# Cross attention in a decoder kernel: value products in halves at odd heads, the other TensorE blocks at even heads

### What is the reference?

```python
q_in = query.transpose(0, 2, 1)          # query = x, key = value = ctx; 16 heads of 8 features
q = _split_heads(jnp.einsum('bsf,of->bso', q_in, Wq) + bq)
k = _split_heads(jnp.einsum('bsf,of->bso', k_in, Wk) + bk)
v = _split_heads(jnp.einsum('bsf,of->bso', v_in, Wv) + bv)
scores = jnp.einsum('bhqd,bhkd->bhqk', q, k) * scale
attn = jax.nn.softmax(scores, axis=-1)
out = jnp.einsum('bhqk,bhkd->bhqd', attn, v)
out = out.transpose(0, 2, 1, 3).reshape(b, -1, NUM_FEATURES)
out = jnp.einsum('bsf,of->bso', out, Wo) + bo
return out.transpose(0, 2, 1)            # then x = layernorm(x + this)
```

### What does the change do?

`attend` now does one half of the context rows (one `c`) for four heads and is called at every odd head: eight calls a batch instead of four. The turning back of the result is cut in two (heads 6 and 8), and the other blocks move to even heads: v of the batch before (0), maxima (2), the output (10, 12), q and k (14). ScalarE's copies and VectorE's `natural` and row sums move to heads that fit. GpSimd clears all four `V` before the rounds instead of in the first of them.

```diff
@@ -629,6 +629,7 @@
     pair = room.sb("pair", [P, KC, NPAR, H])
     shift = room.sb("shift", [NPAR * H, D], BF16)
     HB = 4
+    HALVES = KC * H // HB
     pr = [room.sb(f"pr{j}", [P, KC, D]) for j in range(2 * HB)]
     oT = room.sb("oT", [P, 4, D])
     inverse = room.sb("inverse", [P, KC, H])
@@ -721,10 +722,6 @@
                 nc.gpsimd.tensor_tensor(part[:, 2], rest[:], part[:, 1], ALU.subtract).then_inc(part2, 1)
 
             def work(r, j):
-                if isinstance(r, int) and r < R - 1:
-                    for n in (0, 1) if r == 0 else (r + 1,):
-                        nc.gpsimd.memset(V[n][:, :, :, FD + 1:VW], 0.0)
-                        nc.gpsimd.memset(V[n][:, :, :, FD:FD + 1], 1.0).then_inc(v_cleared, 1)
                 if exists(r):
                     reached(pool, v_made, r - 1)
                     nc.gpsimd.tensor_copy(cin[j % 2][:], ctx[:, bass.ds(r * D, D)]).then_inc(cin_ready, 1)
@@ -733,6 +730,9 @@
 
             split(0)
             split(1)
+            for n in range(R):
+                nc.gpsimd.memset(V[n][:, :, :, FD + 1:VW], 0.0)
+                nc.gpsimd.memset(V[n][:, :, :, FD:FD + 1], 1.0).then_inc(v_cleared, 1)
             rounds(pool, work)
 
         @block.scalar
@@ -756,33 +756,33 @@
                     if exists(r - 2):
                         act.wait_ge(s_made, (r - 2) * H + h + 1)
                         if h % HB == 0:
-                            reached(act, pv_done, (r - 2) * (H // HB) + h // HB - 1)
+                            reached(act, pv_done, (r - 2) * HALVES + KC * (h // HB - 1))
                         nc.scalar.activation(pr[h % (2 * HB)][:], s_ps[h % 2][:], ACT.Exp).then_inc(p_ready, 1)
-                    if h == 3 and exists(r - 3):
-                        act.wait_ge(pv_done, H // HB * (r - 2))
-                        nc.scalar.copy(oT[:, 2:4], o_ps[1][:]).then_inc(oT_copied, 1)
-                    if h == 12 and exists(r + 2):
-                        take_qk(r + 2)
-                    if h == 15 and exists(r + 2):
-                        second_part(r + 2)
-                    if h == 4 and exists(r - 1):
+                    if h == 2 and exists(r + 1) and (not isinstance(r, int) or r > 0):
+                        second_part(r + 1)
+                    if h == 1 and exists(r - 1):
+                        act.wait_ge(v_made, r)
+                        if isinstance(r, int) and r == 1:
+                            act.wait_ge(v_cleared, R)
+                        nc.scalar.copy(V[(j - 1) % R][:, :, :, 0:FD],
+                                       b_ps[:].rearrange("p c (o e) -> p c o e", o=2)[:, :, 0].rearrange(
+                                           "p c (h e) -> p c h e", h=H)).then_inc(v_ready, 1)
+                    if h == 3 and exists(r - 1):
                         act.wait_ge(pair_turned, r)
                         reached(act, shifted, 32 * (r - 1))
                         nc.scalar.copy(shift[:], a_ps[0:NPAR * H, 1]).then_inc(shift_ready, 1)
-                    if h == 9 and exists(r - 3):
+                    if h == 4 and exists(r - 3):
+                        act.wait_ge(pv_done, HALVES * (r - 2))
+                        nc.scalar.copy(oT[:, 2:4], o_ps[1][:]).then_inc(oT_copied, 1)
+                    if h == 11 and exists(r - 3):
                         act.wait_ge(onT_made, r - 2)
                         nc.scalar.activation(onT[:], a_ps[:, 0], ACT.Identity,
                                              bias=bias[:, 2:3]).then_inc(onT_copied, 1)
-                    if h == 11 and exists(r - 2):
-                        act.wait_ge(pv_done, H // HB * (r - 2) + 2)
+                    if h == 12 and exists(r - 2):
+                        act.wait_ge(pv_done, HALVES * (r - 2) + HALVES // 2)
                         nc.scalar.copy(oT[:, 0:2], o_ps[0][:]).then_inc(oT_copied, 1)
-                    if h == 14 and exists(r):
-                        act.wait_ge(v_made, r + 1)
-                        if isinstance(r, int) and r < R - 1:
-                            act.wait_ge(v_cleared, r + 2)
-                        nc.scalar.copy(V[j][:, :, :, 0:FD],
-                                       b_ps[:].rearrange("p c (o e) -> p c o e", o=2)[:, :, 0].rearrange(
-                                           "p c (h e) -> p c h e", h=H)).then_inc(v_ready, 1)
+                    if h == 15 and exists(r + 2):
+                        take_qk(r + 2)
 
             nc.scalar.mul(bq[:], bias[:, 0:1], SCALE).then_inc(bq_ready, 1)
             act.wait_ge(bq_ready, 1)
@@ -799,19 +799,25 @@
                 nc.tensor.matmul(a_ps[:, 1], w[:, 1], ctx[:, bass.ds(b * D, D)], start=True,
                                  stop=True).then_inc(qk_made, 1)
 
-            def attend(b, i, g):
-
-                if g == 0:
+            def attend(b, i, k):
+
+                if k == 0:
                     pe.wait_ge(v_ready, b + 1)
-                if g % 2 == 0:
-                    reached(pe, oT_copied, 2 * (b - 1) + 1 + g // 2)
+                if k % HB == 0:
+                    reached(pe, oT_copied, 2 * (b - 1) + 1 + k // HB)
+                g, c = k // KC, k % KC
                 pe.wait_ge(p_ready, b * H + (g + 1) * HB)
-                for c in range(KC):
-                    for n in range(HB):
-                        h = g * HB + n
-                        m = nc.tensor.matmul(o_ps[g // 2][n * VW:(n + 1) * VW, g % 2], V[i][:, c, h],
-                                             pr[h % (2 * HB)][:, c], start=(c == 0), stop=(c == KC - 1))
+                for n in range(HB):
+                    h = g * HB + n
+                    m = nc.tensor.matmul(o_ps[g // 2][n * VW:(n + 1) * VW, g % 2], V[i][:, c, h],
+                                         pr[h % (2 * HB)][:, c], start=(c == 0), stop=(c == KC - 1))
                 m.then_inc(pv_done, 1)
+
+            def turn_back(c):
+                to = (a_ps, b_ps)[c][:].rearrange("p c s -> p (c s)")
+                for k in range(4):
+                    m = nc.tensor.transpose(to[:, k * P:(k + 1) * P], oT[:, k, c * P:(c + 1) * P], ident[:])
+                return m
 
             def work(r, j):
                 i = (j - 2) % R
@@ -833,14 +839,25 @@
                             m = nc.tensor.matmul(m_ps[h % 2][:, c], QS[j][:, h, c * P:(c + 1) * P],
                                                  KS[j][:, h], start=True, stop=True)
                         m.then_inc(m_made, 1)
-                    if h == 11 and exists(r + 2):
-                        reached(pe, onT_copied, r - 2)
-                        reached(pe, shift_ready, r)
-                        pe.wait_ge(qk_taken, r + 2)
-                        project_qk(r + 2)
-                    if h == 1 and exists(r - 3):
-                        attend(r - 3, (j - 3) % R, 3)
-                    if h == 5 and exists(r - 3):
+                    if h in (1, 3) and exists(r - 3):
+                        attend(r - 3, (j - 3) % R, HALVES - 2 + h // 2)
+                    if h == 0 and exists(r - 1):
+                        reached(pe, norm.row_ready, r - 3)
+                        pe.wait_ge(cin_ready, r)
+                        for c in range(KC):
+                            m = nc.tensor.matmul(b_ps[:, c, 0:P], cin[(j - 1) % 2][:, c * P:(c + 1) * P], w[:, 2],
+                                                 start=True, stop=True)
+                        m.then_inc(v_made, 1)
+                    if h == 2 and exists(r - 1):
+                        pe.wait_ge(pair_ready, r)
+                        reached(pe, o_ready, r - 3)
+                        if exists(r + 1):
+                            pe.wait_ge(qk_taken, r + 2)
+                        for c in range(KC):
+                            m = nc.tensor.transpose(a_ps[0:NPAR * H, 1, c * P:(c + 1) * P],
+                                                    pair[:, c].rearrange("p n h -> p (n h)"), ident[:])
+                        m.then_inc(pair_turned, 1)
+                    if h == 6 and exists(r - 3):
                         pe.wait_ge(oT_copied, 2 * (r - 2))
                         if exists(r + 1):
                             pe.wait_ge(qk_taken, r + 2)
@@ -850,38 +867,25 @@
                         if exists(r - 1):
                             pe.wait_ge(shift_ready, r)
                             pe.wait_ge(v_ready, r)
-                        for c, to in enumerate((a_ps, b_ps)):
-                            for k in range(4):
-                                m = nc.tensor.transpose(to[:].rearrange("p c s -> p (c s)")[:, k * P:(k + 1) * P],
-                                                        oT[:, k, c * P:(c + 1) * P], ident[:])
-                        m.then_inc(nat_made, 1)
-                    if h == 2 and exists(r - 1):
-                        pe.wait_ge(pair_ready, r)
-                        reached(pe, o_ready, r - 3)
-                        if exists(r + 1):
```

(30 more changed lines are left out.)

### What did one profiled run look like?

How to read it: one execution, slowest core, us unless ns; L and a number is a source line. 1 busy time by engine, 2 the same in 40 slices (tenths; PEclk the granted TensorE clock), 3 DMA queues, 4 the chain that set the end, 5 groups by cost and what they waited for, 6 DMA issues and landing times. The chain is left out here.

```text
span 1694.9 us, 30334 instructions
## 1 busy us (share of the span) xinstructions
PE 1444.8 (85%) x9462; PEld 1154.7 (68%) x9462; DVE 1131.4 (67%) x2796; ACT 986.4 (58%) x2395; POOL 731.6 (43%) x634
## 2 busy tenths in 40 slices
PE   6999999999998479999968899996946677999980
PEld 5888888888887245555537766674736656999970
DVE  6886666656656667777735543436669885888877
ACT  6876666666666257777763343432458785555551
POOL 4776666665664121111000156642225304666653
PEclk9999999999999579999986899997887857999995
DMA  4210000000000343223114368861000054999967
GB/s 143 69 56 21 1 1 1 1 1 1 1 1 1 92 129 78 72 72 82 36 37 134 108 169 233 229 163 70 3 1 1 1 209 127 276 280 281 280 203 246
DMA packets 83330, 165.61 MB, mean 98 GB/s; under 512 B 11969, under 2 KB 54737, under 8 KB 80881
## 3 DMA queue, kind: packets, MB, share of 16 engines
q1 hardware_dynamic: 67680, 131.87, 25.8%
q0 software_dynamic: 15072, 31.76, 7.1%
q10 hardware_dynamic: 432, 0.20, 0.0%
HBM read 129.75 MB, written 33.51 MB: 96 GB/s over the span
## 5 line engine op out<-in xcount | busy, mean ns | idle before, releaser
L308 POOL TENSOR_TENSOR all_ctx<-all_ctx,A_sin 128x512 f32<-128x512 f32 x127 | 169.8, 1337 | 190.6 <-ACT all_ctx L338 190.6
L911 DVE TENSOR_REDUCE B_negmax<-bank 128x2 f32<-128x512 f32 x256 | 165.0, 688 | 51.4 <-PE bank L833 48.8
L760 ACT ACTIVATE B_pr<-bank 128x512 f32<-128x512 f32 x256 | 147.9, 602 | 71.0 <-PE bank L824 68.8
L337 ACT COPY all_ctx<-bank 64x512 f32<-64x512 f32 x127 | 74.1, 583 | 155.6 <-DVE A_qT L542 153.1
L2423 PE MATMUL bank<-F_t,F_w 128*128 128x128 f32 x1264 | 155.9, 278 | 0.4 <-ACT F_t L2318 0.4
L2423 PEld LDWEIGHTS bank<-F_t,F_w 128*128 128x128 f32 x1264 | 149.2, 194 | 0.8 <-issue 0.8
L833 PE MATMUL bank<-B_KS,B_QS 128*128 128x256 bf16 x512 | 103.5, 287 | 18.5 <-DMA B_QS<-spread 14.5
L530 DVE RECIPROCAL A_inverse<-A_total 128x4 f32<-128x4 f32 x64 | 11.3, 176 | 153.4 <-ACT all_ctx L381 153.4
L824 PE MATMUL bank<-B_QS,B_KS 128*128 128x256 bf16 x512 | 99.7, 279 | 12.3 <-DMA B_QS<-B_shift 7.8
L2255 POOL DMA_INDIRECT all_ctx<-rows,F_index x79 | 76.9, 974 | 72.1 <-DVE F_index L2537 48.3
L185 PE MATMUL bank<-A_xT_hi,A_wqk_hi 128*128 128x512 f32 x256 | 106.6, 416 | 0.0
(11 more groups left out here) (435 smaller groups left out, 4318.4 us busy)
## 6 DMA issues: line engine op xcount, KB each, us to landing
F_w<-in_m_wb SPq DMA_DIRECT2D x79, 514.0 KB
C_lines<-in_f_wb SPq DMA_DIRECT2D x18, 608.0 KB, 5.4
BC_up<-in_f_wb SPq DMA_DIRECT2D x14, 608.0 KB, 4.5
spread<-B_part SPq DMA_DIRECT2D x16, 384.0 KB, 2.8
c_acc<-C_zero SPq DMA_DIRECT2D x2, 2304.0 KB
BC_down<-in_f_wb SPq DMA_DIRECT2D x7, 608.0 KB, 5.5
all_ctx<-in_wqk SPq DMA_DIRECT2D x16, 256.0 KB, 2.8
F_w_all<-in_m_w SPq DMA_DIRECT2D x1, 4096.0 KB, 12.9
```

Of the source, the lines that this page charges most:

```text
L308: nc.gpsimd.tensor_tensor(to, to, sin[:, None, :].to_broadcast([P, BG, P]), ALU.mult).then_inc(turned[i], 1)
L760: nc.scalar.activation(pr[h % (2 * HB)][:], s_ps[h % 2][:], ACT.Exp).then_inc(p_ready, 1)
L911: nc.vector.tensor_reduce(negmax[:, :, g], m_ps[g % 2][:], AX.X, ALU.max, negate=True).then_inc(max_ready, 1)
```

### How fast was the old version?

| | |
|---|---|
| time, median of 3 | 1695.79 us |
| the profiled execution: its time, its span | 1696.71 us, 1694.9 us |
| TensorE matmuls busy | 1444.8 us, 85% of the span |
| VectorE busy | 1131.4 us, 67% |
| ScalarE busy | 986.4 us, 58% |
| GpSimd busy | 731.6 us, 43% |
| exponentials, line 760 | 147.9 us busy, 256 of 602 ns; 71.0 us idle before them, 68.8 of it until the scores of line 824 |
| maxima, line 911 | 165.0 us busy, 256 of 688 ns; 51.4 us idle before them |

### What happened to the run time?

Run time went up by 1.2%.

The changed kernel takes 1714.86 us (median of 4 runs, 1713.45 to 1721.45) against 1696.04 us before on the same chip: a ratio of 1.0116 (95% interval 1.0103 to 1.013). The profiled execution took 1721.45 us, its span is 1719.6 us; so about 6 us of the 24.7 us between the two spans (1719.6 and 1694.9 us) are this execution's own: it is the slowest of the four, and the medians differ by 18.8 us.

A forecast was written before the change was run, and what follows sets the result against it. TensorE, nearly unbroken in steady cross-attention rounds, and ScalarE were taken to wait for each other. Gains of 0.69 and 0.5 us less 0.2 net 1.0 us a round; 14 rounds take 14 us off 1695.8: 1682 us, range 1668 to 1698.

The forecast's parts named there:

- the transfers would fit, "barely", into one round: Shift rows of q and k: their landing was thought to fit, barely, in the 2.4 us left, capping the gain.
- chain of 13.1 us: From the q copy at head 15 (709.50) to the end of issuing the shift rows (722.63 us), landing not included.
- transfers that bind: Later q/k projections leave the transfers about one round; if they bind, the kernel takes 1703 us; chance of slower 0.10.
- the clump of ScalarE's copies: ScalarE's copies at heads 15 to 4, said to stretch the q/k chain to 17 us in the slower case.
- the 1.0 that the sum gave: Net gain claimed for each cross-attention round: 1.0 us, making it 15.5 us, over 14 rounds.
- the wait for the shift copy at the turning back: TensorE's wait before turning back the context rows; shift copy goes first, turning back a head later: 0.69 us a round off.
- TensorE's weight loads for scores: They wait for exponentials 1.5 us a round; even spacing should give back about a third, 0.5 us.
- the charge for eight half blocks: Products with the values: halves start the narrow tiles eight times instead of four, charged 0.2 us a round.

### Why was the prediction wrong?

Predicted were 1682 us, a gain of 14; measured were 1714.86 us, a loss of 19.

**The main cause of the loss** is where the change puts ScalarE's second bf16 part of q and k: behind the exponential of head 2 of the next round. That exponential needs the round's scores, and the round's first scores wait for the transfers that the second part of the batch before set off. So second part, GpSimd's third part, the way through DRAM, the shift rows and their landing make a loop that has to fit in one round: 4.97 us from the first scores to sending the parts, 6.85 us to sending the shift rows, 6.10 us to their landing, 17.92 us, against rounds of 16.51 us before. In the profiled execution of the changed kernel, the slowest of four, a round takes 18.50 us on average. With the second part alone moved back to head 15 of the same round the changed kernel took 1699.8 us; with the projections of q and k moved back as well 1687.5 us; with the projections alone moved back 1718.9 us. With the late timing of this chain alone put into the kernel before, products with the values untouched, it took 1715.9 us.

**The step that failed** is that the transfers would fit, "barely", into one round: after a chain of 13.1 us, from the copy of q to the end of issuing the shift rows, a round of 15.5 us leaves 2.4 us, and the rows were thought to land in these. The way in which it would end slower had been named, transfers that bind, but priced at 1703 us and given a chance of 0.10. Two things were wrong in the sum:

- The chain of 13.1 us was measured in the kernel before and carried over. There the second part starts 712.67 - 710.44 = 2.23 us after the first part starts. In the changed kernel it starts 710.65 - 706.27 = 4.38 us after it, in the next round 5.40 us, and the chain takes 720.57 - 705.33 = 15.2 us. The prediction does not name the move of the second part; at most it is one copy in the clump of ScalarE's copies, and its wait for the scores stands in no term.
- The landing took 725.47 - 720.57 = 4.9 us after the end of issue, not 2.4. It had been so before the change: by the completion counts of that trace the rows issued from 704.92 us on were complete at 710.85, 4.7 us after the end of issue and only 1.25 us ahead of the first scores that need them (712.10). The shift rows go out right behind the stacked rows on the same queue, and these take 6.2 us from the end of their issue to use, as a run that sends the shift rows ahead of them shows.

From the copy of q to the next-but-one round's first scores the changed kernel needs 725.47 - 705.33 = 20.1 us; the kernel before had 712.10 + 16.51 - 709.50 = 19.1 us for the same way and hardly waited, and the change moved the start of the chain toward the end of the round.

**The forecast gain was right in small part only.** With the projections and the second part put back early the changed kernel is 8 us faster than the kernel before, not 14, and a steady round gains 0.16 us (16.51 to 16.35), not the 1.0 that the sum gave; most of the 8 us lies in the first and last rounds, which the sum did not treat. Of its three terms one came true: the wait for the shift copy at the turning back (7.6 us in 11 rounds before) does not stand in the waits after. The exponentials' wait for scores also falls, from 47.1 to 36.7 us in 190 us. But TensorE's weight loads for scores, which were to wait a third less for exponentials, wait more: 29.6 us instead of 16.9. And the charge for eight half blocks was too small: a whole block holds TensorE for 711.01 - 710.00 = 1.01 us in the kernel before, a half for 713.04 - 712.47 = 0.57 us in the changed one, so 8 x 0.57 - 4 x 1.01 = 0.52 us a round, where 0.2 was charged. Some waiting for the shift rows is left as well (2.0 us on the matmuls, 6.7 us on the weight loads, of 190 us), and two of the ten rounds take 17.5 instead of about 16 us, four rounds apart, once in a pass of the hardware loop. What makes these longer was not tried.

**The clock** adds to the loss and does not cause it. Of two neighbouring rounds of the changed kernel one has a granted clock of 0.91 and takes 19.19 us, the other 1.00 and 17.92 us; even the faster one is 1.4 us longer than a round before. With the late projections and the late second part put into the kernel before, the granted clock of 650 to 840 us is 1.00, and that kernel loses 20 us all the same.

### What carries over to other kernels?

When work is moved between rounds of a software pipeline, follow each long chain of copies and transfers round to the instruction that waits for it, and ask whether any link now stands, in its engine's program order, behind that very instruction. If so the chain has become a loop of one round, and its length, landing included, is a floor under the round that smoother work on an engine outside the loop does not lower. A chain's length read from the trace before holds only for its old place, and a transfer that hardly waits may have landed just in time, here with 1.25 us to spare: its slack has to be measured to the landing, not to the end of issue.

### What was not expected of the hardware?

- A small transfer behind a row of larger ones lands with them. For the transfers of `B_shift` in the changed kernel the trace gives

```profile
DMA to landing us min/median/max: 1.8/2.4/6.3
```

and the 16 KB of shift rows, sent behind 768 KB of stacked rows, were there only 4.9 us after the end of their issue. The median misleads. Of the completion counts of the two rows issued from 719.37 us on, half had come by 721.76 us, 2.4 us later; the other half came from 724.88 to 725.34 us, together with the last counts of the stacked rows (724.93 us), and TensorE can start only with the last. With the rows sent first all their counts came within 717.66 - 715.21 = 2.45 us. The Trainium skill, "DMA: Bandwidth & Descriptors", section "Queues, rings and completion order", says that each DMA engine takes the descriptors of one ring in order, and that a completion count lands only after earlier writes of that engine. The trace agrees for the second half of the counts, which came only as the stacked rows were done; the first half came earlier.
- Sending those small rows first does not help when the large ones bind: it cost 0.8 us ahead of the parts' first transfer, and the kernel took 1727.6 us.
- A half block of four-way narrow matmuls costs more than half a whole one, 0.57 against 1.01 us.
